# Indices, dense parts and x transposes rearranged ahead of a recommendation tower's interaction

**Profiler page.** One profiled execution on the slowest core, in us unless ns is written; L12 is line 12 of the kernel. 1 busy time (PEld: TensorE's weight loads), 2 busy tenths in 40 slices (PEclk: granted clock), 3 DMA queues, 4 the chain that ended last, 5 costly groups with the idle time before them and its releaser, 6 DMA issues. The chain is left out here.

```text
span 228.0 us, 4605 instructions
## 1 busy us (share of the span) xinstructions
PE 196.0 (86%) x1940; PEld 138.1 (61%) x1940; DVE 151.8 (67%) x158; ACT 58.0 (25%) x145; POOL 157.6 (69%) x164
## 2 busy tenths in 40 slices
PE   0009799999676999899899979989999999998995
PEld 0006366595242586387377448648787979796873
DVE  3439999999969839819918933982718365472630
ACT  2210355055310132131041122213231323232322
POOL 3777777777877777777777777777777777775000
PEclk9999999999997999999999999999999999999999
DMA  5999999979590289998999969918954940000000
GB/s 156 242 318 404 241 416 388 218 191 324 144 262 7 52 182 325 365 225 295 331 198 398 240 142 352 220 16 218 346 125 170 322 83 10 9 9 9 0 3 0
DMA packets 36490, 45.38 MB, mean 199 GB/s; under 512 B 26635, under 2 KB 29942, under 8 KB 33142
## 3 DMA queue, kind: packets, MB, share of 16 engines
q1 hardware_dynamic: 31328, 43.76, 62.8%
q0 software_dynamic: 5120, 1.32, 5.3%
q10 hardware_dynamic: 22, 0.01, 0.0%
HBM read 39.80 MB, written 5.28 MB: 198 GB/s over the span
## 5 line engine op out<-in xcount | busy, mean ns | idle before, releaser
L319 POOL DMA_INDIRECT e_nat<-in_tbl_dram,ids x160 | 157.4, 984 | 51.3 <-issue 48.4
L502 DVE TENSOR_TENSOR prod<-x_odd,bank 128x1024 f32<-128x1024 f32 (+1 forms) x30 | 45.4, 1570 | 32.8 <-issue 26.1
L502 DVE TENSOR_TENSOR prod<-x_even,bank 128x2048 f32<-128x2048 f32 (+1 forms) x25 | 44.7, 1854 | 24.4 <-issue 21.9
L601 PE MATMUL bank<-prod,c_all 128*32 128x128 f32 (+1 forms) x880 | 47.3, 331 | 6.2 <-DVE prod L502 6.2
L529 PE MATMUL bank<-late,small_parts 125*64 125x512 bf16 x216 | 36.1, 402 | 18.2 <-DVE late L479 17.7
L529 PEld LDWEIGHTS bank<-late,small_parts 125*64 125x64 bf16 x216 | 20.0, 113 | 33.0 <-issue 18.0
L479 DVE TENSOR_SCALAR late<-x_odd,const 125x2048 bf16<-125x2048 f16 x54 | 36.3, 743 | 2.9 <-DMA x_odd<-idx 2.9
L601 PEld LDWEIGHTS bank<-prod,c_all 128*32 128x32 f32 x880 | 24.7, 110 | 20.4 <-DVE prod L502 10.9
L628 PE MATMUL bank<-z,late 128*128 128x128 f32 (+1 forms) x176 | 32.3, 328 | 0.0
L639 PE MATMUL bank<-h,late 128*128 128x128 f32 (+1 forms) x176 | 30.4, 325 | 0.1
L639 PEld LDWEIGHTS bank<-h,late 128*128 128x128 f32 x176 | 26.1, 191 | 2.7 <-ACT h L401 0.3
(11 more groups left out here) (46 smaller groups left out, 116.8 us busy)
## 6 DMA issues: line engine op xcount, KB each, us to landing
x_even<-x_by_f SPq DMA_DIRECT2D x12, 1024.0 KB, 12.2
x_odd<-x_by_f SPq DMA_DIRECT2D x12, 1024.0 KB, 9.7
x_by_f<-x_t SPq DMA_DIRECT2D x32, 160.0 KB, 4.6
x_nat<-in_r_x_dram SPq DMA_DIRECT2D x8, 624.0 KB, 5.3
x_odd<-idx SPq DMA_DIRECT2D x6, 512.0 KB, 7.4
e_nat<-in_tbl_dram,ids POOLq DMA_INDIRECT x160, 2.8
prod<-n_dense_and_weights_dram SPq DMA_DIRECT2D x1, 1536.0 KB, 8.3
prod<-in_sel_a_dram SPq DMA_DIRECT2D x1, 1280.0 KB, 11.8
```

Of the source, the lines that this page charges most:

```text
L319: nc.gpsimd.indirect_dma_start(e_nat[:, g, n * D:(n + 1) * D], None, T[f"tbl_{t}"], bass.IndirectOffsetOnAxis(ap=ids[:, g, t:t + 1], axis= ...
L502: nc.vector.tensor_tensor(piece[n % NPR][:, 0:HALF_H * wd].rearrange("p (h n) -> p h n", n=wd), x, e, ALU.mult).then_inc(prod_ready, 1)
L601: ins = nc.tensor.matmul(zp[32 * q:32 * q + 32, half * W:half * W + wd], c_all[:, k, pair, :], piece[n % NPR][:, pair * wd:(pair + 1) * wd ...
```

**Old kernel.**

| what | us |
| --- | --- |
| device time, median of 3 | 231.86 |
| profiled execution, its time | 229.84 |
| its span | 228.0 |
| busy PE / DVE / ACT / POOL | 196.0 / 151.8 / 58.0 / 157.6 |
| first one-hot row on VectorE (L479) starts | 15.66 |
| second dense subtraction (L469) starts | 58.70 |
| first product on VectorE (L502) starts | 64.84 |
| last E transpose but one (L567) starts | 209.36 |

**Computes.**

```python
e = stack([tbl_t[ids[:, t]] for t in range(16)], axis=1)     # 2048 x 16 x 16
A  = repeat(x0, s, axis=1)                                   # x0 = r_x0: 2048 x 39 x 16
Bm = repeat(e, f, axis=2).reshape(b, s * f, d)
z  = einsum('bnh,bnd,nk,khd,kd->bkh', A, Bm, alpha, w, hv)   # 2048 x 16 x 16
h  = concatenate([z.reshape(2048, 256), dense_ctx], axis=1)  # dense_ctx: 2048 x 16
h  = maximum(h @ W_top1 + b_top1, 0)                         # 512
h  = maximum(h @ W_top2 + b_top2, 0)                         # 256
y  = h @ W_top3
```

**Change tried.** The small tables' indices are loaded, stored as float16 and (two of six) broadcast on ScalarE's queue, and SyncE's queue begins with the gathers' first ids. The dense input and weights come as five blocks of 16 rows x 512 (80 partitions) instead of 128 x 3072. ScalarE copies them to PSUM, VectorE subtracts with one operand there, and the three parts are written to DRAM and read back by 17 DMAs into the rows where the matmuls want them. The x transposes stand after one-hot rows 8 and 42 instead of before the rows and after row 12. The first E transpose is issued four one-hot rows before the end, and each spread waits only for the PSUM bank that it overwrites.

```diff
@@ sync
-            sp.dma_start(idx_flat[:], T["small_ids"]...).then_inc(idx_in, 16)
             sp.dma_start(ids[:, 0:SUB], ids_rows[:, 0:SUB]).then_inc(ids_in[0], 16)
+            sp.dma_start(small[:], T["alpha_and_tables"]).then_inc(small_in, 16)
+            sp.dma_start(const[:], T["const"]).then_inc(const_in, 16)
+            sp.dma_start(ids[:, SUB:], ids_rows[:, SUB:]).then_inc(ids_in[1], 16)
+            sp.dma_start(vectors[:], T["vectors"]).then_inc(vectors_in, 16)
+            for n in range(2):
+                sp.wait_ge(idx_all[n], 16)
             load_x_nat(0)
...
-            for n in range(NDENSE):
+            for n in range(2, NDENSE):
                 sp.dma_start(idx[n], idx_dram[n:n + 1, :].to_broadcast([P, B])).then_inc(idx_all[n], 16)
...
-            sp.dma_start(dense_w, T["dense_and_weights"]).then_inc(dense_in, 16)
+            for a in range(DENSE_BLOCKS + WEIGHT_BLOCKS):
+                sp.dma_start(dense[D * a:D * a + D], T["dense_and_weights"][0:D, DB * a:DB * a + DB]).then_inc(dense_in, 16)
...
+            sp.wait_ge(dense_low, 1)
+            sp.dma_start(dense_dram, dense_part).then_inc(dense_out, 16)
+            load_dense_parts()
@@ scalar
+            act.dma_start(idx_flat[:], T["small_ids"]...).then_inc(idx_in, 16)
+            act.wait_ge(idx_cast, 1)
+            act.dma_start(idx_dram..., idx_flat16[:]).then_inc(idx_out, 16)
...
+            act.wait_ge(idx_out, 16)
+            for n in range(2):
+                act.dma_start(idx[n], idx_dram[n:n + 1, :].to_broadcast([P, B])).then_inc(idx_all[n], 16)
...
-                nc.scalar.activation(dense_parts[:], dense_w, ACT.Copy).then_inc(dense_cast, 1)
+                nc.scalar.activation(dense_whole, dense, ACT.Copy).then_inc(dense_cast, 1)      # PSUM, n == 0
+                nc.scalar.activation(dense_part[:, n], dense if n == 0 else dense_rest, ACT.Copy).then_inc(dense_cast, 1)
@@ vector
-                for cols, factor in ((slice(0, B), pick[:, n:n + 1]), (slice(B, B + N1), pick[:, 2 + n:3 + n]), (slice(B + N1, DW), -1.0)):
-                    nc.vector.scalar_tensor_tensor(out=out[:, cols], in0=dense_parts[:, cols], scalar=factor, in1=dense_w[:, cols],
-                                                   op0=ALU.mult, op1=ALU.add).then_inc(done, 1)
+                if n == 0:
+                    nc.vector.tensor_tensor(dense_rest, dense_whole, dense_part[:, 0], ALU.subtract).then_inc(dense_left, 1)
+                else:
+                    nc.vector.tensor_tensor(dense_part[:, 2], dense_rest, dense_part[:, 1], ALU.subtract).then_inc(dense_low, 1)
...
+                if n == X0_AFTER:          # 8; X1_AFTER is 42
+                    dve.wait_ge(zeroed, 3)
+                    transpose_x(0)
@@ tensor
+                if u == 0:
+                    pe.wait_ge(oh_kept, 4 * (NPAIR - 1) + c + 1)
...
+                if n == FIRST_E_AFTER:     # NCH - 4
+                    pe.wait_ge(c_ready, 4)
+                    transpose_e(0)
             pe.wait_ge(sel_ready, 8)
-            pe.wait_ge(oh_kept, 4 * NPAIR)
```

More of the change, by code:

```diff
@@ L65 @@
 LOW = slice(4 * D, 6 * D)
+LOW_2 = slice(4 * D, 5 * D)
+DB = 512
+DENSE_BLOCKS, WEIGHT_BLOCKS = B // DB, N1 // DB
+DROWS = (DENSE_BLOCKS + WEIGHT_BLOCKS) * D
 DW = B + 2 * N1
@@ L81 @@
 LAST_OF_PAIR = [max(k for k, o in enumerate(OH_ORDER) if o[0] == n) for n in range(NPAIR)]
-X1_AFTER = 12
+X0_AFTER, X1_AFTER = 8, 42
+DENSE_LEFT_AFTER, DENSE_LOW_AFTER = 28, 33
 X_AHEAD = 3
@@ L90 @@
 ALPHA_AFTER, C_AFTER = LAST_OF_PAIR[0], LAST_OF_PAIR[1]
+FIRST_E_AFTER = NCH - 4
 WHOLE = 5
@@ L189, in interaction_tower @@
         al = prod[:, sel_a_f:sel_a_f + al_f].rearrange("p (k d r) -> p k d r", k=NPIECE, d=DD)
-        dense_w = prod[:, NPR * HALF_H * W - DW:]
+        dense_f = (NPR - 1) * HALF_H * W
+        dense = prod[0:DROWS, dense_f:dense_f + DB]
+        dense_part = prod[0:DROWS, dense_f + DB:dense_f + DB + 3 * DB // 2].bitcast(BF16).rearrange("p (k n) -> p k n", k=3)
         idx2 = [x[:].bitcast(F16).rearrange("p (t b) -> p t b", b=B) for x in (x0_odd, x1_odd, x2_odd)]
@@ L204, in interaction_tower @@
         AL_BANK = bank[4:7]
+        dense_whole, dense_rest = bank[5][0:DROWS, 0:DB], bank[6][0:DROWS, 0:DB]
         C_BANK = [bank[7][:, 128 * k:128 * k + 128] for k in range(4)] + [bank[4][:, 0:128]]
@@ L217, in interaction_tower @@
         gathered_last = [sem(f"gathered_last{c}") for c in range(3)]
-        dense_in, dense_cast, dense_left, dense_ready = sem("dense_in"), sem("dense_cast"), sem("dense_left"), sem("dense_ready")
+        dense_in, dense_cast, dense_left, dense_low = sem("dense_in"), sem("dense_cast"), sem("dense_left"), sem("dense_low")
+        dense_out, dense_ready = sem("dense_out"), sem("dense_ready")
         small_hi, small_left, small_mid, small_lo = (sem(n) for n in ("small_hi", "small_left", "small_mid", "small_lo"))
@@ L238, in interaction_tower @@
         idx_dram = nc.dram_tensor("idx16", [NDENSE, B], F16, kind="Internal").ap()
+        dense_dram = nc.dram_tensor("dense_by_part", [DROWS, 3, DB], BF16, kind="Internal").ap()
         x_dram = nc.dram_tensor("x_by_f", [STEPS, XT * P, W], F32, kind="Internal").ap()
@@ L264, in load_x @@
                 sp.dma_start(xp[c][s % 2][:], src.to_broadcast([rows, times, HALF_H * W])).then_inc(x_in[c][s % 2], 16)
-            sp.dma_start(idx_flat[:], T["small_ids"].rearrange("t (a n) -> (t a) n", a=96 // NDENSE)).then_inc(idx_in, 16)
-            sp.dma_start(ids[:, 0:SUB], ids_rows[:, 0:SUB]).then_inc(ids_in[0], 16)
-            load_x_nat(0)
-            sp.dma_start(const[:], T["const"]).then_inc(const_in, 16)
-            sp.dma_start(small[:], T["alpha_and_tables"]).then_inc(small_in, 16)
@@ L271, in _, with load_dense_parts @@
[L271 to L275, removed]
-            for n in range(NDENSE):
+            def load_dense_parts():
+                sp.wait_ge(dense_out, 16)
+                by_feature = dense_dram.rearrange("(a f) k n -> f k a n", f=D)
+                for n, (part, w_part) in enumerate(DENSE_PARTS):
+                    rows = dense_parts[D * n:D * n + D]
+                    sp.dma_start(rows[:, 0:B].rearrange("f (a n) -> f a n", n=DB), by_feature[:, part, 0:DENSE_BLOCKS]).then_inc(dense_ready, 16)
+                    sp.dma_start(rows[:, B:B + N1].rearrange("f (a n) -> f a n", n=DB), by_feature[:, w_part, DENSE_BLOCKS:]).then_inc(dense_ready, 16)
+                sp.dma_start(dense_parts[LOW_2, B + N1:].rearrange("f (a n) -> f a n", n=DB), by_feature[:, 2, DENSE_BLOCKS:]).then_inc(dense_ready, 16)
@@ L277, in _ @@
+            for n in range(2, NDENSE):
                 sp.dma_start(idx[n], idx_dram[n:n + 1, :].to_broadcast([P, B])).then_inc(idx_all[n], 16)
-                if n == 1:
-                    sp.dma_start(vectors[:], T["vectors"]).then_inc(vectors_in, 16)
             sp.dma_start(sel_a_flat, T["sel_a"]).then_inc(sel_a_in, 16)
             sp.dma_start(sel_o_sb[:], T["const_b"][:, B_SO:B_SO + NOT * P]).then_inc(sel_o_in, 16)
+            load_x_nat(1)
+            for a in range(DENSE_BLOCKS + WEIGHT_BLOCKS):
+                sp.dma_start(dense[D * a:D * a + D], T["dense_and_weights"][0:D, DB * a:DB * a + DB]).then_inc(dense_in, 16)
@@ L287, in _ @@
                 load_x(c, 0)
-            store_x_t(1)
-            load_x_nat(3)
-            sp.wait_ge(x_t_out[1], 16 * X_GROUPS)
+            sp.wait_ge(dense_low, 1)
+            sp.dma_start(dense_dram, dense_part).then_inc(dense_out, 16)
+            load_dense_parts()
             for c in range(3):
@@ L294, in _ @@
                 sp.wait_ge(oh_ready[last % NOH], last // NOH + 1)
+                if c == 0:
+                    store_x_t(1)
+                    load_x_nat(3)
+                    sp.wait_ge(x_t_out[1], 16 * X_GROUPS)
                 load_x(c, 1)
@@ L335, in _ @@
         def _(act):
+            act.dma_start(idx_flat[:], T["small_ids"].rearrange("t (a n) -> (t a) n", a=96 // NDENSE)).then_inc(idx_in, 16)
+            act.wait_ge(idx_cast, 1)
+            act.dma_start(idx_dram.rearrange("t (a n) -> (t a) n", a=96 // NDENSE), idx_flat16[:]).then_inc(idx_out, 16)
             act.wait_ge(small_in, 16)
@@ L338, in _, with keep @@
             nc.scalar.activation(small_parts[:, :, 0, :], small[:], ACT.Copy).then_inc(small_hi, 1)
+            act.wait_ge(idx_out, 16)
+            for n in range(2):
+                act.dma_start(idx[n], idx_dram[n:n + 1, :].to_broadcast([P, B])).then_inc(idx_all[n], 16)
             act.wait_ge(small_left, 1)
             nc.scalar.activation(small_parts[:, :, 1, :], small_rest[:], ACT.Copy).then_inc(small_mid, 1)
-            def keep(n):
+            def keep(n, g):
                 last = LAST_OF_PAIR[n]
                 act.wait_ge(oh_used[last % NOH], last // NOH + 1)
-                for g in range(4):
-                    nc.scalar.activation(oh_t[:, n, g * 512:(g + 1) * 512], bank[g][:], ACT.Copy).then_inc(oh_kept, 1)
```

(69 more changed lines are left out.)

**Forecast.** The prediction took GpSimd's row gathers to bound the kernel: 2.7 us from two shorter gathers and the sooner first gather, together 3.1 us, gave 231.86 - 3.1 = 228.8 us with TensorE's tail unchanged, range 227.0 to 231.0.

**Effect.** Change in run time: +2.0%.

The changed kernel took 240.09 us (median of 6, 235.65 to 241.15), the kernel before 231.31 us beside it: slower by a ratio of 1.020 (95% interval 1.012 to 1.029). The ratio rests on two executions, 235.97 and 235.65 us, since the other four (239.39 to 241.15) are over 1.5% longer than the quickest and are left out. Its profiled execution took 235.97 us with a span of 234.2 us, 6.2 us over the 228.0 us of before.

The account below looks back on a forecast made before the run.

Parts of the forecast that it names:

- That step: Dense subtractions: short ones with one PSUM operand leave gathers at about 0.94 us instead of 1.96 and 2.63, gaining 2.7 us.
- the gathers set the end: End of the kernel: GpSimd's queue of 160 row gathers, 0.30 us apart, bounds it, not TensorE.
- an earlier TensorE only waits for them: Last units: TensorE reaching the first product perhaps 10 us earlier mostly turns into waiting for gathers.
- The size: Gathers before the last E transposes: 2.7 us from two gathers plus the sooner first gather, together 3.1 us.
- The sooner start of the gathers: Start of GpSimd's queue: the first gather's ids load no longer stands behind an issue of 0.41 us.
- The slow side that I named: Tail: TensorE, waiting 2 to 4 us before last units, loses its clock, adding about 5 us for 234 us; slower 0.05.

**Why the prediction was wrong.**

I forecast 228.8 us and the kernel took 240.09; the change made it slower, and the cause lies where I had put the gain.

**The main cause** is one gather held up beside VectorE's one-hot rows, where the two new dense subtractions stand. I said that the old dense subtractions, with sources in SBUF, delayed two gathers, and that the new ones, short and with one operand in PSUM, would leave gathers at about 0.94 us as the products do. That step failed. In the changed kernel a gather that began 0.14 us before the end of the first new subtraction took 10.13 us, and the gathers behind it, which feed every unit, came 9.2 us late. Without the subtractions, and with the top weights loaded first, the kernel took 227.12 us; with the subtractions and the weights first it took 240.34 us. With the weights left late, leaving the subtractions out brought the quickest execution from 235.65 to 228.62 us. With both operands of the subtractions in SBUF and the weights first it took 241.45 us with a gather of 10.84 us, so PSUM was neither the cure nor the cause. What I had taken from the products, that gathers beside a short operation with one operand in PSUM keep about 0.94 us, didn't carry over to these subtractions.

Why the subtractions stall a gather stays open. One-hot rows run back to back at 14.00 us for 21, or 0.67 us each, and undisturbed gathers beside them come every 1.32 us (33.85, 35.17, without the subtractions), two rows apart. They fit into step with the rows. The stalled gather stood through 14 one-hot rows and the second subtraction, and ended when the x transposes began, 0.20 us behind their start (44.66 after 44.46); so did the one with the subtractions a row later (44.48 after 44.28), but with both operands in SBUF it ended 0.90 us behind it. It is tempting to say that the rows behind the subtraction are what matters. The kernel before speaks against it, by its timelines of VectorE and GpSimd:

```profile
48.15 0.68 DVE L469 SCALAR_TENSOR_TENSOR prod<-dense_parts,prod 128x512 f32<-128x512 bf16 x1
...
48.69 0.96 POOL L319 DMA_INDIRECT e_nat<-in_tbl_dram,ids  x1 [0.30 <-issue]
...
48.75 10.02 DVE L479 TENSOR_SCALAR late<-x_odd,const 125x2048 bf16<-125x2048 f16 x15
```

Here too a gather begins 0.14 us before the end of a subtraction of 0.68 us, and 15 one-hot rows follow; it took 0.96 us. The stalled one began just so (34.53, the subtraction to 34.67, the next row at 34.60). The two subtractions differ in their operation, their shape (128 x 512 here, 80 x 512 there), their types and what ran before them, and no run separates these. Moving the transposes sooner split the stall in three without shortening it in sum (8.7 us lost).

The Trainium skill, "SBUF — State Buffer", section "SBUF: two separate sides", says that VectorE and GpSimd share a pair of ports under an exclusive lock, which certain VectorE operations (those in a two-port mode, or with two inputs in SBUF against a GpSimd operation that reads SBUF) or a GpSimd operation hold for a whole instruction, whichever starts first. The trace agrees in part: the gather stood while the rows kept their pace of 0.67 us, but through 14 rows and a subtraction, not through one instruction.

**A wait that I left out.** The forecast had no term for the x loads and what is queued behind them. The change stores the second x step behind 17 dense loads, so its x loads moved from 48.90 to 61.66 us, and the top weights, next on the same queue, landed behind them. TensorE stood 11.96 us for them, and its granted clock fell in that wait to the lower of its two levels, 1.2 GHz, and stayed there for about 4 us of work behind it (0.50 from 83 to 87 us). This alone didn't make the loss: with the weights first and the gather still late the kernel took 240.34 us, since TensorE then stood 5.78 and 10.53 us for gathers instead. Without the subtractions, the quickest execution was 228.62 us with the weights late and 227.00 us with the weights first, a price of 1.6 us. The other three with the weights late took 232.45 to 233.79 us, against 227.65 us at most with the weights first; how much of that is the wait isn't shown.

**What held.** I said that the gathers set the end and that an earlier TensorE only waits for them. With both delays removed the chain of work that ended last runs through the gathers back to the load of their ids, and the time was 227.12 us. The size was off: the E transpose that the end hangs on came 2.2 us sooner, not 3.1. The sooner start of the gathers gave 0.35 us in the changed kernel, of 0.41 forecast.

**The slow side that I named** was TensorE losing its clock while it waits for gathers. I put it in the tail, and there it didn't come: in the changed kernel the granted clock was 1.00 in every stretch from 90 us on. With the weights first it was at the lower level around 146 us (0.50), in and after the stop of 10.53 us, so it was a part of that kernel's time. Without the subtractions the longest stop for gathers was 4.0 us.

**What to carry to other kernels.**

When GpSimd's gathers set the end, price a VectorE operation that you add by the gathers that run beside it in the trace, not by its own length or by where its operands lie: 0.68 us of subtraction cost a gather 9.2 us. An operation put into an unbroken row of others should be looked at in the trace of the gathers before anything else. And when loads are moved back on a queue, follow the queue to the loads behind them, here to weights that were needed 12 us before they came.

**What I had not expected of the hardware.**

- A gather could stand for 10.13 us beside operations of 0.67 us each, and nearly the same loss came back in sum (8.7 us) when the row of operations was broken elsewhere. In the kernel before, a gather begun at the same moment of a subtraction of the same length took 0.96 us.
- Loading the weights sooner, which removed a stop of 11.96 us, left the kernel at 240.34 us: TensorE then met late rows twice, once 7.4 us after the gather's issue with x loads in flight, against 3.5 us or less in the changed kernel.
